# A two-layer decoder on 8 cores: logit weights by TensorE, keys and values first, transfers on two queues, leaky pass on ScalarE, inputs added in PSUM

## The chip, the cores and the metric

The program runs on the 8 cores of one Trainium2 chip, on all of them at once. Cores 2b and 2b+1 work on batch element b; each computes both tiles of 128 rows as long as later stages need them, and at the end one half of the rows. No data goes from core to core. The metric is the device time of one execution in microseconds (us), that of the slowest core. The engines of a core are TensorE (PE; its weight loads are PEld), VectorE (DVE), ScalarE (ACT), GpSimd (POOL) and SyncE (SP), which issues transfers.

## The reference

```python
x = LN(x + linear_attention(x, Wq, Wk, Wv, Wo))       # feature map elu(.)+1
x = LN(x + gat(ctx, adj=x))                           # two graph layers, 8 heads
x = LN(x + swiglu(x, ternary(w1), ternary(w3), ternary(w2)))
x = LN(x + causal_rope_attention(x))
x = LN(x + latent_cross_attention(x, ctx))
x = LN(x + moe_top2(x))                               # 8 experts

def gat_layer(x, adj, W, a_self, a_neigh, b):
    feat = einsum('nf,hfo->hno', x, W)
    e = (feat·a_self)[:, :, None] + (feat·a_neigh)[:, None, :]
    e = leaky_relu(e, 0.2) + -1e10 * (1 - adj)
    return elu(softmax(e) @ feat + b)
```

Each batch element has 256 rows of 256 numbers and a context of 256 rows of 64. The "adjacency" of the graph layers is x after the first norm, so the graph softmax can't start before that norm. All is fp32.

## The kernel before

Every engine has one instruction stream, written out by hand and stage by stage; waits are on semaphores, and the order in the code is the order on the engine.

**Stage A** is the linear attention. SP issues all loads in one queue (`load`, L271; L274 to L300). TensorE makes q (L349), then keys and values (L356), each for both tiles. VectorE first waits for `sel` and spreads it into `sel_r`, the 0/1 matrix that TensorE later uses to broadcast rows (L1085), then makes the feature maps together with ScalarE: max(x,0) (L1091), exp (L831, L834), min(exp,1)+max (L1095). TensorE sums keys times values (L367); VectorE masks that (L1099); TensorE forms numerator and denominator (L378); VectorE divides (L1105 to L1108); TensorE transposes (L325) and projects (L394). `residual` (L1062) adds x on VectorE into `R` and takes the statistics, POOL makes the inverse deviation (L1350), and VectorE scales (L1080). From X the mask of the graph layers is made (L1120).

POOL makes the graph layers' logit weights, W times a_self and a_neigh summed in each head (`gat_weights`, L1359), into columns beside `wg0` and `wg1`. TensorE makes the two logit rows of each node from them (`node_rows`, L406) and the node features (L419).

**Stage B** is the graph layers, l = 0 and 1; a unit n is one head of one layer (16). For each: TensorE adds the two logit rows into a 256x256 matrix, held as 128x512 (`edge_sums`, L435, L436), ScalarE makes 0.2 of it (`fifth`, L862), VectorE the minimum of both (`leaky`, L1132; signs are turned), then adds the mask and takes the row extreme (`masked_max`, L1139), ScalarE takes the exponential with row sums (L911), VectorE the reciprocal (L1145), POOL divides (L1356), TensorE turns the matrix (`gat_turn`), and ScalarE (odd n) or VectorE (even n) moves it to `ptb` (L818, L1149). When 4 heads are there, `gat_mix` multiplies them with the features (L460); ScalarE and VectorE make the elu (L891, L1155, L1156). In layer 0 the units' edge sums are made ahead, in stage A. Between units TensorE does pieces of weight products for later stages (`fold`, L480 and L487), VectorE ternary weights (L1200, L1201; nine parts), and ScalarE the sums of absolute weights (`weight_abs`, L869; three). `keep_busy` (L330) are matmuls of 512 columns whose result nothing uses; their numbers stand in the `KEEP_BUSY` tables, and those of a table `_B` come ahead of a `gat_turn`.

**Stages C to F** are the ternary feed-forward (L559, L576), causal attention, cross attention and experts, each followed by `residual` and `norm_scale`, a few `keep_busy` and the transposes of X for the next stage.

## Time and profile before

| | |
|---|---|
| median of 2 runs | 196.96 us (196.05 and 197.87) |
| profiled execution | 195.72 us |
| span of its slowest core, 2 | 193.9 us (the others 189.3 to 193.9) |
| mean granted TensorE clock, core 2 | 0.955 of full |
| busy in the span | PE 163.8, DVE 104.2, ACT 87.7, POOL 52.1 us |
| transfers | 20.41 MB, nearly all in the first 100 us |

The span runs from a core's first to its last instruction; the device time holds 1.8 us more. A row of the trace gives start, duration, engine, line of the code, what is written and read, and in brackets the idle time before it and what ended that. An fp32 matmul shows as two records, so four of them are "x8".

### The profile page before, as it was taken

To read this page: it belongs to the slowest core of one execution; us is meant where nothing else is said; L and a number is where in the kernel's file an instruction comes from. 1 tells how busy PE (TensorE), PEld (TensorE's weight loads), DVE (VectorE), ACT (ScalarE), POOL (GpSimd) and SP (SyncE) were. 2 spreads that over 40 slices of the span, in tenths; PEclk is the share of its full clock that TensorE was granted. 3 is DMA by queue.
4 is the path that set the end of the run, shared out by engine and by line. 5 is a ranking of instruction groups with operands and counts; after the bars stand their busy time and mean duration, and the time that the engine had idled before them with its cause. 6 is when DMAs were issued, how large, how long until landed. Compare 5 with 4: busy or idle time off the path is not lost.

```text
span 193.9 us, 2975 instructions; the slowest of 8 cores (189.3 to 193.9 us)
## 1 busy us (share of the span) xinstructions
PE 163.8 (84%) x1010; PEld 120.8 (62%) x1010; DVE 104.2 (54%) x316; ACT 87.7 (45%) x242; POOL 52.1 (27%) x104
## 2 busy tenths in 40 slices
PE   0875993999997798779989988999976899999990
PEld 0524882899576797348776855676764568456660
DVE  0036368959957988772435548663078633521102
ACT  2006264977327997634552138651277420422220
POOL 1049903455301455072003403331023211000001
PEclk9996579589999999999999999999999999999999
DMA  5899999998000501700198700000000000000000
GB/s 119 231 278 311 265 215 223 345 316 326 14 0 0 207 9 25 303 2 3 47 379 237 314 0 2 0 0 3 0 0 2 3 0 0 0 3 0 0 0 27
DMA packets 5475, 20.41 MB, mean 105 GB/s; under 512 B 1237, under 2 KB 2389, under 8 KB 5013
## 3 DMA queue, kind: packets, MB, share of 16 engines
q1 hardware_dynamic: 5461, 20.23, 34.8%
q8 instruction: 8, 0.13, 0.3%
q14 instruction: 6, 0.05, 0.1%
HBM read 20.09 MB, written 0.13 MB: 104 GB/s over the span
## 4 chain that ended last, share of the span: by engine, by line
PE 67%; DVE 13%; ACT 4%; DMA 4%; issue 4%; POOL 4%; SPq 2%; POOLq 0%; DVEq 0%; ACTq 0%
PE bank L325 9%; PE bank L330 9%; PE bank L780 7%; DMA sel<-c_sel_dram 4%; PE bank L795 4%; PE bank L559 3%; PE bank L487 3%; PE bank L480 3%; POOL pb L1356 3%; PE bank L714 2%; PE bank L501 2%; PE bank L460 2%; PE bank L702 2%; PE bank L734 2%; PE bank L654 2%
## 5 line engine op out<-in xcount | busy, mean ns | idle before, releaser
L330 PE MATMUL bank<-sel_r 104*128 104x512 f32 x86 | 28.7, 448 | 0.7 <-ACT WE L818 0.7
L325 PE MATMUL bank<-ident,pb 128*128 128x128 f32 x128 | 20.4, 283 | 6.7 <-POOL pb L1356 2.9
L1356 POOL TENSOR_SCALAR pb<-pb,sum_b 128x256 f32<-128x256 f32 x32 | 17.1, 549 | 28.4 <-DVE sum_b L1145 28.4
L325 PEld LDWEIGHTS bank<-ident,pb 128*128 128x128 f32 x128 | 15.0, 144 | 12.8 <-POOL pb L1356 9.5
L330 PEld LDWEIGHTS bank<-sel_r 104*128 104x128 f32 x86 | 16.2, 202 | 6.3 <-issue 2.8
L1349 POOL TENSOR_SCALAR veps<-mean_var 128x1 f32<-128x1 f32 x9 | 2.2, 240 | 63.1 <-DVE mean_var L1073 63.0
L911 ACT ACTIVATE pb<-nl,nmax_b 128x256 f32<-128x256 f32 x32 | 16.0, 504 | 5.9 <-DVE nmax_b L1139 5.8
L435 PE MATMUL bank<-trow,sel_r 104*128 104x256 f32 x32 | 10.5, 350 | 3.4 <-DVE nl L1132 3.2
L1139 DVE CUSTOM_DVE_ANT_0 nl<-nl,ft_mask 128x256 f32<-128x256 f32 x32 | 12.9, 441 | 0.2
L1132 DVE TENSOR_TENSOR nl<-bank,nl 128x512 f32<-128x512 f32 x16 | 10.9, 684 | 3.3 <-ACT nl L862 3.3
L818 ACT ACTIVATE ptb<-bank 128x512 f32<-128x512 f32 (+1 forms) x20 | 10.1, 505 | 5.2 <-PE bank L325 5.2
L862 ACT ACTIVATE nl<-bank 128x512 f32<-128x512 f32 x16 | 9.1, 589 | 5.2 <-PE bank L436 5.2
L1322 DVE SCALAR_TENSOR_TENSOR ptb<-bank,combine,ptb 128x256 f32<-128x256 f32 x8 | 3.9, 484 | 14.0 <-ACT ptb L1024 14.0
L967 ACT ACTIVATE pb<-fold_qr,nmin_d 128x256 f32<-128x256 f32 x16 | 8.0, 504 | 5.5 <-DVE nmin_d L1247 5.5
L1001 ACT ACTIVATE pb<-bank,nmax_e 128x256 f32<-128x256 f32 x16 | 7.5, 475 | 5.9 <-DVE nmax_e L1281 5.9
L435 PEld LDWEIGHTS bank<-trow,sel_r 104*128 104x128 f32 x32 | 7.1, 223 | 4.3 <-DVE nl L1132 3.6
L1356 POOL TENSOR_SCALAR pb<-pb,sum_e 128x256 f32<-128x256 f32 x8 | 5.1, 637 | 16.9 <-DVE sum_e L1057 16.9
L436 PE MATMUL bank<-sel_r,trow 104*128 104x256 f32 x32 | 9.3, 315 | 0.0
L487 PE MATMUL bank<-fold_b,fold_q 128*128 128x64 f32 x64 | 8.1, 272 | 1.2 <-ACT fold_b L818 1.2
L1024 ACT ACTIVATE ptb<-bank 128x256 f32<-128x256 f32 x8 | 3.0, 381 | 12.9 <-PE bank L780 12.9
L1356 POOL TENSOR_SCALAR pb<-pb,sum_d 128x256 f32<-128x256 f32 x8 | 5.1, 636 | 13.9 <-DVE sum_d L1057 13.9
L487 PEld LDWEIGHTS bank<-fold_b,fold_q 128*128 128x128 f32 x64 | 7.7, 192 | 1.3 <-ACT fold_b L818 1.3
(178 smaller groups left out, 358.4 us busy)
## 6 DMA issues: line engine op xcount, KB each, us to landing
raw<-ffn_dram SPq DMA_DIRECT2D x3, 768.0 KB, 10.6
fold_o<-moe_dram SPq DMA_DIRECT2D x3, 768.0 KB, 7.0
raw<-moe_dram SPq DMA_DIRECT2D x3, 768.0 KB, 8.0
fold_q<-m_q_dram SPq DMA_DIRECT2D x1, 2048.0 KB, 28.2
fold_o<-m_o_dram SPq DMA_DIRECT2D x1, 2048.0 KB, 33.3
fold_kcq<-m_kcq_dram SPq DMA_DIRECT2D x1, 1536.0 KB, 22.8
fold_q<-moe_dram SPq DMA_DIRECT2D x2, 768.0 KB, 5.1
fold_qr<-m_qr_dram SPq DMA_DIRECT2D x1, 768.0 KB, 16.8
```

The costliest lines, as they stand in the source:

```text
L325: return pe.transpose(dst, src, ident[:])
L330: pe.matmul(b[:], sel_r[:, 0, :], sel_r[:, 0:4, :], start=True, stop=True)
L435: pe.matmul(to, sel_r[:, h, :], trow[:, :], start=True, stop=False)
L436: last = pe.matmul(to, trow[:, s * P:(s + 1) * P], sel_r[:, GH + h, :].unsqueeze(1).broadcast_to([TR, TT, P]), start=False, stop=True)
L487: last = pe.matmul(ps[:, j * MR:(j + 1) * MR], mq[:, h, c * P:(c + 1) * P], fold_b[:, h, :], start=True, stop=True)
L780: last = pe.matmul(ps[:], XT[:, c, 0:P], e_in[e][:, c, :], start=(c == 0), stop=(c == DC - 1))
L818: return act.activation(dst, src, ACT.Copy)
L862: act.activation(nl[:, n % GH, :], bank[EDGE_BANKS[n % 3]][:], ACT.Copy, scale=0.2).then_inc(b_fifth, 1)
L911: last = act.activation(pb[:, n % 4, s * S:(s + 1) * S], nl[:, n % GH, s * S:(s + 1) * S], ACT.Exp, bias=nmax_b[:, n % 4, s:s + 1], scale= ...
L1132: dve.tensor_tensor(to, bank[EDGE_BANKS[n % 3]][:], to, ALU.min).then_inc(b_lr, 1)
L1139: last = dve.tensor_tensor_reduce(nl[:, n % GH, s * S:(s + 1) * S], nl[:, n % GH, s * S:(s + 1) * S], mask[:, s, :], 1.0, BIG, ALU.add, AL ...
L1356: last = pool.tensor_scalar(w, w, sums[:, n % 4, s:s + 1], 1.0, ALU.mult, ALU.mult)
```

## The change

Stage A is written anew. Eight small loads go to ScalarE's own queue, at its stream's start; on SP's queue come XT, then the weights of keys and values, then those of q. The logit weights are made by TensorE from transposed graph weights and a block form of a_self and a_neigh, both new inputs (`logit_weights`), and ScalarE copies them; POOL's `gat_weights` and a load of 512 KB broadcast to all partitions are gone, and POOL spreads `sel`. Keys and values are computed ahead of q. `keep_busy` now multiplies an array of ones (`warm`), and nine of them come first of all.

The leaky pass is one instruction of ScalarE with the function Prelu, from PSUM to `nl` (`slopes`); VectorE's `leaky` is gone. The rows carry a factor of 0.2 so that the slope below zero is 5. In layer 0 all eight come ahead of the first exponential, and the three `weight_abs` behind the first three exponentials. In layer 1 ScalarE moves every fourth turned matrix instead of every second. The first `gat_mix` of a layer is taken ahead of the last `gat_turn`.

The residual's addition is a matmul of X with the identity, accumulated into the projection's bank (`add_input`); `R` and VectorE's addition are gone, statistics and scaling read PSUM. In the feed-forward out_scale is multiplied into the hidden values (one VectorE instruction as before). For the graph norm the four last transposes become accumulating matmuls with the identity.

```diff
...
-        FIFTH_AFTER, LEAKY_AFTER = {0: (5, 6), 1: (7,)}, {0: (3, 4), 1: (5, 6), 2: (7,)}
+        LRELU = 0.2
...
-            return n % 2 == 1
+            return n % 2 == 1 if n < GH else n % 4 == 3
...
-        KEEP_BUSY = (6, 8, 11, 14)
-        KEEP_BUSY_B = [8] + [1] * (GH - 1) + [0] * GH
-        KEEP_BUSY_ROWS = (2, 3, 1)
+        KEEP_BUSY_A = (9, 2, 2, 2, 4)
+        KEEP_BUSY = (8, 9, 10, 12)
+        KEEP_BUSY_E = (3, 1)
+        KEEP_BUSY_B = [6] + [1] * (GH - 1) + [0] * (GH - 2) + [2, 2]
+        KEEP_BUSY_ROWS = (4, 4, 2)
...
             load(XT[:], a["x_t"], "xt")
+            load(wa[:, 2 * D:6 * D], a["wa"][:, 2 * D:6 * D], "wkv")
             load(wa[:, 0:2 * D], a["wa"][:, 0:2 * D], "wq")
-            load(wa[:, 2 * D:6 * D], a["wa"][:, 2 * D:6 * D], "wkv")
-            load(ga, a["gat_a"].partition_broadcast(P), "ga")
-            load(wg0[:, 0:GF], a["gat_w0"], "wg0")
-            load(CT[:], a["ctx_t"], "ctxt")
-            load(sel[:], a["c_sel"], "sel")
-            load(block_mask[:], a["c_block"], "block")
-            load(wg1[:, :, 0:GF], a["gat_w1"], "wg1")
+            load(X[:], a["x"], "x")
             load(wa[:, 6 * D:8 * D], a["wa"][:, 6 * D:8 * D], "wo")
-            load(X[:], a["x"], "x")
-            load(ident[:], a["c_ident"], "ident")
-            load(gbias[:], a["gat_b"], "gb")
+            load(mqr, a["m_qr"], "qr")
+            load(mkcq, a["m_kcq"], "mkcq")
             for i, n in enumerate(("ffn1", "ffn3", "ffn2")):
                 load(w_raw[i], a[n], n)
-            load(mqr, a["m_qr"], "qr")
-            load(mkcq, a["m_kcq"], "mkcq")
+            load(wg1[:, :, 0:GF], a["gat_w1"], "wg1")
+            load(wt1, a["gat_w1_t"], "wt1")
...
-                    pe.matmul(b[:], sel_r[:, 0, :], sel_r[:, 0:4, :], start=True, stop=True)
+                    pe.matmul(b[:], warm[:, 0:P], warm[:], start=True, stop=True)
+            def add_input(L, t):
+                pe.wait_ge(x_ready, norm_index(L - 1, t) + 1) if L else None
+                ps = claim(Y_BANKS[L][t], (x_ready, norm_index(L, t) + 1))
+                pe.matmul(ps[:, 0:D], ident[:], X[:, t, :], start=True, stop=False)
...
+                pe.wait_ge(warm_ready, 1)
+                keep_busy(claim(7), KEEP_BUSY_A[0])
                 pe.wait_ge(ld["xt"], 16)
+                pe.wait_ge(ld["wkv"], 16)
+                for t in range(TT):
+                    ps = claim(1 + t, (f_done, 1 + t), (v_done, t + 1))
+                    for c in range(DC):
+                        last = pe.matmul(ps[:], XT[:, c, t * P:(t + 1) * P], wa_kv[:, c, :],
+                                         start=(c == 0), stop=(c == DC - 1))
+                    last.then_inc(kv_ps, 1)
                 pe.wait_ge(ld["wq"], 16)
-                ps = claim(0, (f_done, 1))
+                ps = claim(0, (f_done, 3))
                 for oc in range(DC):
                     for c in range(DC):
                         last = pe.matmul(ps[:, oc * S:(oc + 1) * S], wa_q[:, c, oc * P:(oc + 1) * P], XT[:, c, :],
                                          start=(c == 0), stop=(c == DC - 1))
                 last.then_inc(q_ps, 1)
-                pe.wait_ge(ld["wkv"], 16)
-                for t in range(TT):
-                    ps = claim(1 + t, (f_done, 2 + t), (v_done, t + 1))
-                    for c in range(DC):
-                        last = pe.matmul(ps[:], XT[:, c, t * P:(t + 1) * P], wa_kv[:, c, :],
-                                         start=(c == 0), stop=(c == DC - 1))
-                    last.then_inc(kv_ps, 1)
+                logit_weights(0)
...
                 ps = claim(5, (kvm_done, 1))
+                keep_busy(ps, KEEP_BUSY_A[1])
...
+                    if t == 0:
+                        keep_busy(ps, KEEP_BUSY_A[2])
...
+                pe.wait_ge(ld["x"], 16)
+                for t in range(TT):
+                    add_input(0, t)
                 pe.wait_ge(ld["wo"], 16)
                 for t in range(TT):
                     pe.wait_ge(at_done, t + 1)
-                    ps = claim(Y_BANKS[0][t], (r_done, t + 1))
+                    ps = bank[Y_BANKS[0][t]]
                     for c in range(DC):
                         last = pe.matmul(ps[:, 0:D], at[:, c, t * P:(t + 1) * P], wa_o[:, c, :],
-                                         start=(c == 0), stop=(c == DC - 1))
+                                         start=False, stop=(c == DC - 1))
                     last.then_inc(y_ready, 1)
                 for n in range(2, GH):
+                    if n == 5:
+                        keep_busy(claim(2), KEEP_BUSY_A[4])
                     edge_sums(n)
+            def logit_weights(l):
+                ps = claim(3 + l, (wg_done, l + 1))
+                pe.wait_ge(ld["head_a"], 16)
+                pe.wait_ge(ld[("wt0", "wt1")[l]], 16)
+                for f in range(1 + l):
+                    for c in range(DC):
+                        w = wt1[:, c, f * P:(f + 1) * P] if l else wt0[:, c, :]
+                        last = pe.matmul(ps[0:w.shape[-1], f * 2 * GH:(f + 1) * 2 * GH], w, head_a[:, l, c, :],
+                                         start=(c == 0), stop=(c == DC - 1))
+                last.then_inc(lw_ps, 1)
...
-                        if n == 1:
+                        if n == 4:
                             weight_sums()
-                    gat_mix(2 * l)
+                        if n == 3:
+                            logit_weights(1)
+                        if n == first + 6:
+                            gat_mix(2 * l)
                     keep_busy(claim(2), KEEP_BUSY_ROWS[2])
                     gat_mix(2 * l + 1)
+                for t in range(TT):
+                    add_input(1, t)
...
+                    if m < 2:
+                        keep_busy(ps, KEEP_BUSY_E[m])
...
+                load(wt0, a["gat_w0_t"], "wt0")
+                load(head_a, a["gat_a"], "head_a")
+                load(wg0[:, 0:GF], a["gat_w0"], "wg0")
+                load(CT[:], a["ctx_t"], "ctxt")
+                load(sel[:], a["c_sel"], "sel")
+                load(block_mask[:], a["c_block"], "block")
+                load(ident[:], a["c_ident"], "ident")
+                load(gbias[:], a["gat_b"], "gb")
                 for t in range(TT):
-                    act.wait_ge(f_max, t + 2)
+                    act.wait_ge(f_max, t + 1)
                     act.activation(f_e[:, 1, t * D:(t + 1) * D], bank[1 + t][:, 0:D], ACT.Exp).then_inc(f_exp, 1)
                     copy(vo[:, t, :, 0:P], bank[1 + t][:, D:2 * D].rearrange("p (c n) -> p c n", c=DC)).then_inc(v_done, 1)
-                weight_abs(0)
+                act.wait_ge(f_max, 3)
+                act.activation(f_e[:, 0, :], bank[0][:], ACT.Exp).then_inc(f_exp, 1)
+                logit_weights(0)
...
-                fifth(0)
-                fifth(1)
+                slopes(0)
+                slopes(1)
...
-                weight_abs(1)
-                for n in range(2, 5):
-                    fifth(n)
+                for n in range(2, GH):
+                    slopes(n)
+            def logit_weights(l):
+                act.wait_ge(consts_ready, 1)
+                act.wait_ge(lw_ps, l + 1)
...
-                act.activation(nl[:, n % GH, :], bank[EDGE_BANKS[n % 3]][:], ACT.Copy, scale=0.2).then_inc(b_fifth, 1)
+                act.activation(nl[:, n % GH, :], bank[EDGE_BANKS[n % 3]][:], ACT.Prelu, alpha=1.0 / LRELU).then_inc(b_lr, 1)
...
-                        if n == 1:
-                            weight_abs(2)
+                        if l and k + 2 < GH:
+                            slopes(n + 2)
+                        if n in (0, 1, 2):
+                            weight_abs(n)
...
-                    node_exp(2 * l)
+                        if n == 4:
+                            logit_weights(1)
+                        if k == GH - 1:
+                            node_exp(2 * l)
...
-                    y = bank[Y_BANKS[L][t]][:, 0:D]
-                    if L == 2:
-                        link(dve.scalar_tensor_tensor(R[:, t, :], y, out_scale[:], X[:, t, :], ALU.mult, ALU.add))
-                    else:
-                        link(dve.tensor_tensor(R[:, t, :], y, X[:, t, :], ALU.add))
-                    dve.sem_inc(r_done, 1)
-                    link(dve.bn_stats(stat6[:, n, :], R[:, t, :]))
+                    link(dve.bn_stats(stat6[:, n, :], bank[Y_BANKS[L][t]][:, 0:D]))
...
-                dve.wait_ge(ld["sel"], 16)
-                dve.tensor_copy(sel_r[:], sel[:].unsqueeze(2).broadcast_to([TR, 2 * GH, P])).then_inc(sel_ready, 1)
-                sources = [(qf[:].rearrange("p a b -> p (a b)"), bank[0][:], f_e[:, 0, :])]
-                sources += [(kf[:, t, :], bank[1 + t][:, 0:D], f_e[:, 1, t * D:(t + 1) * D]) for t in range(TT)]
-                for i, (to, src, _) in enumerate(sources):
-                    dve.wait_ge(kv_ps if i else q_ps, max(i, 1))
+                dve.memset(warm[:].bitcast(F32), 1.0).then_inc(warm_ready, 1)
...
-            def leaky(n):
-                dve.wait_ge(b_fifth, n + 1)
-                to = nl[:, n % GH, :]
-                dve.tensor_tensor(to, bank[EDGE_BANKS[n % 3]][:], to, ALU.min).then_inc(b_lr, 1)
...
-                    node_elu(2 * l)
+                        if k == GH:
+                            node_elu(2 * l)
...
-            gat_weights(0)
-            pool.wait_ge(ld["wg1"], 16)
-            gat_weights(1)
+            pool.wait_ge(ld["sel"], 16)
+            pool.tensor_copy(sel_r[:], sel[:].unsqueeze(2).broadcast_to([TR, 2 * GH, P])).then_inc(sel_ready, 1)
...
```

On TensorE, at the start of the program, before (`wa` the attention's weights, XT the input transposed, `pte` of the change the transposed graph weights):

```order
L349 MATMUL bank<-XT,wa 128x256 [waits ld_wq,ld_xt]
L349 MATMUL bank<-XT,wa 128x256 x3
L356 MATMUL bank<-wa,XT 128x512 [waits ld_wkv]
L356 MATMUL bank<-wa,XT 128x512 x3
L367 MATMUL bank<-vo,early 128x136 [waits a_v,a_feat,consts]
L367 MATMUL bank<-vo,early 128x136 [waits a_v,a_feat]
L367 MATMUL bank<-vo,early 128x136 x2
L406 MATMUL bank<-CT,wg 104x256 [waits wg_done,ld_ctxt]
```

The same place now:

```order
L328 MATMUL bank<-warm 128x512 [waits warm_ready]
L328 MATMUL bank<-warm 128x512 x8
L355 MATMUL bank<-wa,XT 128x512 [waits ld_wkv,ld_xt]
L355 MATMUL bank<-wa,XT 128x512 x3
L362 MATMUL bank<-XT,wa 128x256 [waits ld_wq]
L362 MATMUL bank<-XT,wa 128x256 x3
L423 MATMUL bank<-pte 64x16 [waits ld_wt0,ld_head_a]
L423 MATMUL bank<-pte 64x16
L328 MATMUL bank<-warm 128x512 [waits consts]
L328 MATMUL bank<-warm 128x512
L375 MATMUL bank<-vo,early 128x136 [waits a_v,a_feat] x2
```

The first product with data needs XT and the keys' and values' weights, and q's products stand behind it.

On ScalarE, around the first exponentials of the graph layers, before (L862 is `fifth`, L911 the exponential, L869 `weight_abs`):

```order
L862 ACTIVATE nl<-bank 128x512 [waits b_z] x3
L911 ACTIVATE pb,sum_b<-nl,nmax_b 128x256 [waits b_e,ld_gb]
L911 ACTIVATE pb,sum_b<-nl,nmax_b 128x256
L862 ACTIVATE nl<-bank 128x512 [waits b_z] x2
L911 ACTIVATE pb,sum_b<-nl,nmax_b 128x256 [waits b_e]
L911 ACTIVATE pb,sum_b<-nl,nmax_b 128x256
L862 ACTIVATE nl<-bank 128x512 [waits b_z]
L869 ACTIVATE WE,abs_sum<-raw 128x1536 [waits c_abs,ld_ffn2]
```

The same place now (L916 is `slopes`, L965 the exponential, L923 `weight_abs`):

```order
L916 ACTIVATE nl<-bank1 128x512 [waits b_z]
L965 ACTIVATE pb,sum_b<-nl,nmax_b 128x256 [waits b_e,ld_gb]
L965 ACTIVATE pb,sum_b<-nl,nmax_b 128x256
L923 ACTIVATE WE,abs_sum<-raw 128x1536 [waits ld_ffn1]
L965 ACTIVATE pb,sum_b<-nl,nmax_b 128x256 [waits b_e]
L965 ACTIVATE pb,sum_b<-nl,nmax_b 128x256
L923 ACTIVATE WE,abs_sum<-raw 128x1536 [waits c_abs,ld_ffn3]
L965 ACTIVATE pb,sum_b<-nl,nmax_b 128x256 [waits b_e]
L965 ACTIVATE pb,sum_b<-nl,nmax_b 128x256
L923 ACTIVATE WE,abs_sum<-raw 128x1536 [waits c_abs,ld_ffn2]
```

All slopes of layer 0 now stand ahead of exponential 0, and a weight sum between exponentials 0, 1, 2 and 3.

On TensorE, at the end of graph layer 0, before (L325 is the turn, L460 `gat_mix`, L411 the rows of layer 1):

```order
L325 MATMUL bank<-ident,pb 128x128 [waits b_norm]
L325 MATMUL bank<-ident,pb 128x128 x3
L460 MATMUL bank<-ptb,ft_mask 32x256 [waits b_eva,b_ft,b_ev]
L460 MATMUL bank<-ptb,ft_mask 32x256 x7
L330 MATMUL bank<-sel_r 128x512 [waits b_ev]
L460 MATMUL bank<-ptb,ft_mask 32x256 [waits b_eva,b_ev,b_lr]
L460 MATMUL bank<-ptb,ft_mask 32x256 x7
L480 MATMUL bank<-fold_qr,fold_kcq 128x64 x6
```

The same place now:

```order
L486 MATMUL bank<-ptb,ft_mask 32x256 [waits b_eva,b_ft,b_ev,wg_done]
L486 MATMUL bank<-ptb,ft_mask 32x256 x7
L328 MATMUL bank<-warm 128x512 [waits b_eva]
L323 MATMUL bank<-ident,pb 128x128 [waits b_norm]
L323 MATMUL bank<-ident,pb 128x128 x3
L328 MATMUL bank<-warm 128x512 [waits b_ev]
L328 MATMUL bank<-warm 128x512
L486 MATMUL bank<-ptb,ft_mask 32x256 [waits b_eva,b_ev,b_lr]
L486 MATMUL bank<-ptb,ft_mask 32x256 x7
```

Heads 0 to 3 are mixed ahead of the turn of head 7 instead of behind it; two `keep_busy` stand where the mix stood.

## Rows read from the trace of the kernel before

**Rows 1.** Chain of waits: start us, duration us, what, on core 2.

```profile
4.01 8.61 DMA sel<-c_sel_dram
12.64 1.50 DVE sel_r L1085
...
35.97 3.41 PE bank L330 x8
...
43.13 0.44 PE bank L325 x4
...
44.70 0.44 PE bank L325 x4
...
50.35 0.66 PE bank L325 x4
```

**Rows 2.** Timeline 0 to 36 us: start, duration, engine, line, out<-in.

```profile
5.49 3.75 PE L349 MATMUL bank<-XT,wa 128*128 128x256 f32 x8 [5.49 <-DMA wa<-wa_dram]
9.55 3.70 PE L356 MATMUL bank<-wa,XT 128*128 128x512 f32 x8 [0.31 <-DMA wa<-wa_dram]
14.06 1.34 DVE L1091 TENSOR_SCALAR early<-bank 128x512 f32<-128x512 f32 x3
15.40 1.74 DVE L1095 SCALAR_TENSOR_TENSOR early<-early 128x512 f32<-128x512 f32 x3
16.79 2.15 PE L367 MATMUL bank<-vo,early 128*128 128x136 f32 x8 [3.54 <-DVE early L1095]
...
19.84 1.91 PE L419 MATMUL bank<-wg,CT 64*128 64x256 f32 x4
21.68 2.18 PE L378 MATMUL bank<-ptb,early 128*128 128x136 f32 x8
26.58 1.96 PE L394 MATMUL bank<-wa,early 128*128 128x256 f32 x8 [0.15 <-issue]
33.33 0.51 ACT L911 ACTIVATE pb<-nl,nmax_b 128x256 f32<-128x256 f32 x1 [2.71 <-DVE nmax_b L1139]
33.84 0.49 ACT L911 ACTIVATE pb<-nl,nmax_b 128x256 f32<-128x256 f32 x1
```

**Rows 3.** Windows: stretch, length, busy by engine, PEclk (granted clock), DMA share, GB/s.

```profile
5.00:10.00 5.00, 4.20 (x9) 2.82 (x10) 0.00 (x0) 0.00 (x0) 0.00 (x0) 1.00 0.85 233
...
17.00:25.00 8.00, 8.00 (x29) 6.69 (x30) 2.77 (x11) 2.80 (x5) 6.88 (x15) 0.50 1.04 260
40.00:50.00 10.00, 10.00 (x83) 9.33 (x81) 8.25 (x33) 6.85 (x24) 6.62 (x12) 1.00 0.83 296
58.00:75.00 17.00, 14.72 (x122) 14.16 (x122) 14.25 (x52) 15.34 (x47) 6.52 (x14) 1.00 0.18 62
```

**Rows 4.** Groups by line: busy us, mean ns of one | idle before.

```profile
L1132 DVE TENSOR_TENSOR nl<-bank,nl 128x512 f32<-128x512 f32 x16 | 10.9, 684 | 3.3 <-ACT nl L862 3.3
L862 ACT ACTIVATE nl<-bank 128x512 f32<-128x512 f32 x16 | 9.1, 589 | 5.2 <-PE bank L436 5.2
L869 ACT ACTIVATE WE<-raw 128x1536 f32<-128x1536 f32 x3 | 4.4, 1478 | 1.3 <-DMA raw<-ffn_dram 1.3
```

**Rows 5.** Timeline, end of a graph layer: PE at 55 us, VectorE at 77 to 81.

```profile
55.28 1.03 PE L411 MATMUL bank<-ht,wg 128*104 128x256 f32 x4
...
77.44 0.75 DVE L1201 SCALAR_TENSOR_TENSOR raw_r<-raw,half_scale,early 128x512 fp32r<-128x512 f32 x1
...
81.00 0.48 DVE L1156 SCALAR_TENSOR_TENSOR ht<-bank,gbias,g_e 128x256 f32<-128x256 f32 x1
```

**Rows 6.** Timeline from 133 us, the norm between causal and cross attention.

```profile
133.22 0.42 DVE L1070 TENSOR_TENSOR R<-bank,X 128x256 f32<-128x256 f32 x1 [0.79 <-PE bank L679]
...
134.13 2.79 PE L330 MATMUL bank<-sel_r 104*128 104x512 f32 x11
135.44 0.41 DVE L1080 TENSOR_SCALAR X<-R,mean_var,rstd 128x256 f32<-128x256 f32 x1 [1.00 <-POOL rstd L1350]
136.76 0.38 PE L325 MATMUL bank<-ident,X 128*128 128x128 f32 x2
```

136 lines of the change are left out of this document (67 added, 69 removed).

## The prediction

> **What bounds the kernel now.** I read the chain of waits first. For the first 16 us no arithmetic sets the pace: a transfer of 6.5 KB, `sel`, is on the chain for 8.6 us, and after it VectorE's spreading of it for 1.5 us [rows 1]. The timeline shows what stood behind: q's products ended at 9.24 and those of keys and values at 13.25, but VectorE's first pass over them starts at 14.06 [rows 2]. TensorE then idles 3.5 us until 16.79. The windows show the price: from 17 to 25 the granted clock is 0.50, 1.2 GHz instead of 2.4 [rows 3]. Two fp32 products of 256 columns took 1.91 us there (L419), the four of L378 2.18 [rows 2]. The first exponential of the graph layers comes at 33.33. Eight `keep_busy` then cost 3.41 us at the low clock [rows 1], and TensorE is full from 40 to 50 [rows 3]. In layer 1 ScalarE is the fullest engine, 15.34 of 17 us, TensorE has 14.72 and VectorE 14.25 [rows 3]. Behind the graph layers the change touches only norms and fillers.
>
> **First stage.** The first product now waits for XT and the weights of keys and values. Before, these landed at 9.55 with q's 256 KB ahead of them [rows 2]; at 233 GB/s [rows 3] these are 1.1 us, so 8.4 is the early bound. The eight small loads, 365 KB, are 1.6 us at that rate if all pass first: 10.0 is the late one. I take 9.0, as small loads and large ones should both get a part. Nine `keep_busy` at half clock (3.41/8 = 0.43 us each) run from about 1.3 to 5.2, so TensorE idles 3.8 us before the data comes. An idle time of 3.5 us cost it the clock before, so I take half clock at 9.0: in before, too, the first four products took 3.75 us and the same form 1.96 later [rows 2]. Keys and values took 3.70 at full clock; now the first two of four products take 3.70 and the others 1.85; q 1.96. That is 16.5. If the clock were full, it is 14.7.
>
> Behind q come its max, exp and add: half of 1.34, 0.59 (ScalarE on 512 elements), half of 1.74, together 2.1, with hand-overs 2.2 [rows 2, 4]. They hide the product of keys and values, 1.1 at full clock, two `keep_busy` and the logit weights (two products of 16 columns, taken as 0.3, where two of 256 took 1.91 at half clock), 1.9 in all. The rows of layer 0 wait only for ScalarE's small copy; at 18.1 they and the features start, three products of 256 columns at half of 0.96 each, and L378's four take half of 2.18: with hand-overs the numerator is there at 20.8. Before it was 23.86 [rows 2]. **Gain 3.1.**
>
> From there to the first exponential it was 9.47 us. Now: edge sums of two units at full clock 0.95, two `keep_busy` 0.5 (0.25 each by the eleven in 2.79 [rows 6]), transposes 0.45, two `add_input` 0.9 (half of L394's 1.96, for two of its four products), projection 1.96, then edge sums of six units 2.8, four `keep_busy` 1.0 and the last slope 0.6: 9.1. The other arm, the norm, is shorter: statistics, inverse and scaling as before without two additions of 0.42, mask and first maximum end at +7.9. The second arm decides, because all slopes stand ahead of exponential 0. **Gain 0.4**; exponential 0 starts at 29.8. POOL's spreading of `sel` is not shown; between VectorE's 1.5 us and four times that it is hidden, since `sel` is read at 20.8.
>
> **Layer 0.** ScalarE now sets the pace. A pair of exponentials takes 1.0 (33.33 to 34.33), eight 7.8; three `weight_abs` of 1.48 are now all in this stretch, 4.4; two moves and a fold copy of about 0.5 and the copy of layer 1's logit weights, 0.7, make 2.2; reciprocal and POOL's division 1.2. That is 15.6 to the last turn, against 50.35 - 33.33 = 17.0 [rows 1, 2, 4]. TensorE needs 1.57 us for a unit when full (turns at 43.13 and 44.70 [rows 1]) and is no longer full, so its clock must hold with less work. **Gain 1.4.** The last turn is at 45.4.
>
> From that turn to the rows of layer 1 it was 4.93 [rows 1, 5]. Moving the mix of heads 0 to 3 ahead takes 1.0 away, but VectorE has four ternary parts of 1.25 and two elus of 0.8 in the same place and order, and by its sum the second elu ends 4.8 behind the turn. **Gain 0.**
>
> **Layer 1.** Rows to first exponential lose `leaky`: **gain 0.7** [rows 4]. In the loop ScalarE loses one move of 0.5, and TensorE gets the mix, 1.0, and two to four fillers. At the end VectorE's parts 6 and 7 now stand between the first and the second elu, and elu 3 ends 0.8 later behind the last turn than before [rows 5]. I book the loop and its end at nothing. All of VectorE's 10.9 us of `leaky` [rows 4] is thus worth 0.7: VectorE was not what the chain waited for.
>
> **Norms and fillers.** An addition is 0.42, and 0.57 to the next instruction [rows 6]; where there are two tiles, both are on the chain, 1.1. After the graph layers this shortens the norm, but eight `keep_busy` instead of six now end last: 0. Feed-forward: two `add_input` in a full TensorE, -0.9, against 1.1. Causal: its `add_input` costs 0.3 and one filler less gives 0.25; X was ready at 135.85 and the transposes came at 136.76, so the addition was covered by fillers [rows 6]. Cross: two fillers less, +0.5, one `add_input`, -0.2. Experts: -0.4 and +0.6. **Gain 0.7.**
>
> **Sum.** 3.1 + 0.4 + 1.4 + 0.7 + 0.7 = 6.3. Against the profiled execution's 195.72 that is 189.4. The two runs had 196.05 and 197.87, so the profiled one was quick; I forecast 189.9.
>
> **A rule that speaks against two queues.** `sel` waited 8.6 us behind 1.5 MB on one queue [rows 1]. The Trainium skill, page "DMA: Bandwidth & Descriptors", section "Issuing engines are not separate DMA queues", says that transfers of all issuing engines run on the same 16 DMA engines and interleave, and that a second issuer saves only issue time. The trace before has one queue and can't show it. By it the keys' weights would land at the late bound, 10.0, and the forecast would be 190.9; the small loads would still pass those behind which they stood.
>
> **Rivals.**
> The clock holds through the start: if nine `keep_busy` raise it and it stays, q is ready 1.8 us sooner: 188.1. Against it stands the idle 3.8 us.
> The weights come late, at 10.0, by sharing: 190.9.
> TensorE is the bound in layer 1: it had 14.72 of 17 us [rows 3] and gets 1.0 of mix and 1.0 of fillers: 191.9.
> Prelu costs more than a scaled copy. Nothing in the trace has its price; the nearest row is the copy's 589 ns, and an exponential of 256 elements with a pointer operand takes 504 [rows 2, 4], which speaks against a doubling. Doubled, six slopes in layer 0 end 3.3 later and eight in layer 1 add 4.7: 197.9. The page "ScalarE: Activation LUTs" of the Trainium skill, section "Step-by-step: what each stage is for", has the same rate per element for every function, which would leave this rival nothing.
> Slower: TensorE falls to 1.2 GHz in layer 0, now that it works 1.57 of some 1.95 us per unit. Units would then take 3.14, the last turn is at 31 + 1.2 + 7 x 3.14 = 54.2 instead of 45.4, and the time 198.7. It decides from 6.3 us of full-clock work done at half clock. Against it: a full engine got the clock back at 40 [rows 3].
> The small loads landing no sooner, so that the change doesn't do what it says, is the second rival with `sel` at 12.6, which POOL still turns in time.
>
> **Chances.** Forecast 0.44, full clock 0.20, late weights 0.12, layer 1 bound 0.12, more gain than all these 0.04, Prelu 0.04, slower 0.04. The range of 186.8 to 193.2 holds the first four with a us or more at each end and leaves out the rest and their tails. A measurement of this kernel can tell about 2% from no change, here 193.0: faster 0.84 (the first three, most of the fourth, and the fifth), within 2% 0.13, slower 0.03. The forecast's own range is 188.6 to 191.2.
>
> **What would show it.** Keys' products start at 8.4 to 10 and run at half rate for 3.7 us; the numerator ends near 21; exponential 0 starts near 30, right behind the eighth slope; ScalarE has no gaps of note between exponentials 0 and 7; granted clock 1.00 from 17 on; the last turn of layer 0 near 45; rows of layer 1 to its first exponential 4.2 instead of 4.9. Wrong would be a start of the data later than 10.5, a clock of 0.50 anywhere between 20 and 75, or a slope above 0.8 us.

## The result, and the profile after

The change makes the kernel slower by 8.8%: 213.5 us (median of 11 runs, 212.6 to 215.1) against 196.6 (10 runs), ratio 1.088, 95% interval 1.083 to 1.094. The profiled execution took 214.0 us, its cores' spans are 204.3 to 212.2; the rows below are of core 1, the slowest. A ratio, and a time given below for one or two executions, takes only those in which both halves of the chip ran at the same pace.

First the page: busy time, the granted clock in 40 slices (PEclk, in tenths of full), the two queues, the chain by engine.

```profile
span 212.2 us, 3053 instructions; the slowest of 8 cores (204.3 to 212.2 us)
PE 186.7 (88%) x1072; PEld 138.9 (65%) x1072; DVE 92.7 (44%) x293; ACT 86.9 (41%) x243; POOL 44.3 (21%) x85
...
PEclk9999559855555999999999999999999789999999
...
q1 hardware_dynamic: 4752, 19.69, 30.8%
q10 hardware_dynamic: 997, 0.37, 0.9%
...
PE 72%; DMA 10%; ACT 7%; DVE 4%; issue 3%; POOL 2%; ACTq 1%; POOLq 0%
```

VectorE has 11.5 us less to do than before and TensorE is busy for 23 us more. Half of that is `keep_busy`, here called fillers; the page has 86 of them before and 114 now:

```profile
L330 PE MATMUL bank<-sel_r 104*128 104x512 f32 x86 | 28.7, 448 | 0.7 <-ACT WE L818 0.7
```

```profile
L328 PE MATMUL bank<-warm 128*128 128x512 f32 x114 | 40.3, 469 | 4.2 <-DVE warm L1135 1.4
```

But the clock too is at a half, in slices 5, 6 and 9 to 13, which makes old work longer. And a transfer holds a tenth of the chain.

The transfers of ScalarE's queue: size, and us from issue to landing.

```profile
block_mask<-c_block_dram ACTq DMA_DIRECT2D x1, 68.0 KB, 20.6
...
wg<-gat_w_dram ACTq DMA_DIRECT2D x1, 64.0 KB, 8.3
...
ident<-c_ident_dram ACTq DMA_DIRECT2D x1, 64.0 KB, 19.8
```

The chain of waits: start, duration, what. It answers to [rows 1].

```profile
3.67 20.62 DMA block_mask<-c_block_dram
24.32 0.45 DVE ptb L1160
24.82 2.18 PE bank L386 x8
...
36.29 1.58 ACT nl L916 x3
37.87 0.98 ACT pb L965 x4
...
42.98 1.04 PE bank L323 x4
...
46.16 0.85 PE bank L323 x4
```

68 KB are under way for 20.6 us. The numerator (L386) ends at 27.0.

The timeline (columns as in [rows 2]) for exponential 0, the last turn of layer 0, the rows of layer 1 (L436) and its first exponential:

```profile
37.74 0.52 ACT L965 ACTIVATE pb<-nl,nmax_b 128x256 f32<-128x256 f32 x1
...
65.38 1.05 PE L323 MATMUL bank<-ident,pb 128*128 128x128 f32 x4
...
71.26 1.02 PE L436 MATMUL bank<-ht,wg 128*104 128x256 f32 x4
...
75.44 0.51 ACT L965 ACTIVATE pb<-nl,nmax_b 128x256 f32<-128x256 f32 x1 [0.36 <-DVE nmax_b L1190]
```

The first turn (L323) is at 40.48, the next 2.4 us later, and the six others follow at distances of 3.0 to 4.7 us. The timeline for the first products and POOL's spreading of `sel`; then the windows (as in [rows 3]).

```profile
6.50 5.71 PE L355 MATMUL bank<-wa,XT 128*128 128x512 f32 x8 [0.85 <-DMA wa<-wa_dram]
...
12.05 1.89 PE L362 MATMUL bank<-XT,wa 128*128 128x256 f32 x8
...
16.98 1.89 POOL L1428 CAST sel_r<-sel 104x2048 fp32r<-104x2048 f32 x1 [15.57 <-DMA sel<-c_sel_dram]
```

```profile
20.00:25.00 5.00, 0.18 (x1) 0.18 (x2) 0.65 (x2) 0.00 (x0) 0.00 (x0) 0.59 0.96 260
...
45.00:50.00 5.00, 5.00 (x23) 4.64 (x23) 2.73 (x13) 2.64 (x11) 3.14 (x5) 0.50 0.46 156
50.00:55.00 5.00, 4.91 (x23) 4.64 (x22) 0.22 (x2) 3.32 (x12) 0.93 (x2) 0.50 0.00 0
...
75.00:95.00 20.00, 18.17 (x152) 16.16 (x150) 13.67 (x52) 15.62 (x48) 8.40 (x16) 1.00 0.33 107
```

Keys and values start at 6.5, before the forecast's 9.0; from 20 to 25 every engine waits while the transfers run at 260 GB/s. From 45 to 55 TensorE is busy for 9.91 of 10 us, at 1.2 GHz, where before it had 2.4 from 40 on [rows 3].

| to core 1's | forecast | measured |
|---|---|---|
| end of the numerator | 20.8 | 27.0 |
| first exponential | 29.8 | 37.7 |
| last turn of layer 0 | 45.4 | 65.4 |
| rows of layer 1 | 50.3 | 71.3 |
| first exponential of layer 1 | 54.5 | 75.4 |
| end of the span | 188.1 | 212.2 |

Of the 24 us, 8 arise before the first exponential, 12 in layer 0, 4 behind it.

### The profile page after: what moved, and what is told of

The parts are those of the page before. It is cut to its first block, busy times and chain, and to the rows that moved or that the text cites. A ratio compares the mean times of both kernels' runs of the same rounds, so it can differ in the third digit from the quotient of the medians.

```text
span 212.2 us, 3053 instructions; the slowest of 8 cores (204.3 to 212.2 us)
## 1 busy us (share of the span) xinstructions
PE 186.7 (88%) x1072; PEld 138.9 (65%) x1072; DVE 92.7 (44%) x293; ACT 86.9 (41%) x243; POOL 44.3 (21%) x85
## 3 DMA queue, kind: packets, MB, share of 16 engines
q1 hardware_dynamic: 4752, 19.69, 30.8%
## 4 chain that ended last, share of the span: by engine, by line
PE 72%; DMA 10%; ACT 7%; DVE 4%; issue 3%; POOL 2%; ACTq 1%; POOLq 0%
PE bank L328 11%; DMA block_mask<-c_block_dram 10%; PE bank L323 10%; PE bank L812 7%; PE bank L506 5%; PE bank L825 3%; PE bank L589 3%; PE bank L486 3%; PE bank L513 3%; PE bank L744 3%; PE bank L766 2%; PE bank L334 2%; POOL pb L1406 2%; PE bank L527 2%; PE bank L732 2%
## 5 line engine op out<-in xcount | busy, mean ns | idle before, releaser
L328 PE MATMUL bank<-warm 128*128 128x512 f32 x114 | 40.3, 469 | 4.2 <-DVE warm L1135 1.4
L328 PEld LDWEIGHTS bank<-warm 128*128 128x128 f32 x114 | 22.3, 213 | 11.4 <-issue 2.7
L323 PE MATMUL bank<-ident,pb 128*128 128x128 f32 x128 | 23.2, 311 | 5.0 <-POOL pb L1406 2.6
L1406 POOL TENSOR_SCALAR pb<-pb,sum_b 128x256 f32<-128x256 f32 x32 | 18.7, 597 | 36.9 <-DVE sum_b L1196 36.8
L323 PEld LDWEIGHTS bank<-ident,pb 128*128 128x128 f32 x128 | 17.1, 159 | 12.5 <-POOL pb L1406 6.2
L965 ACT ACTIVATE pb<-nl,nmax_b 128x256 f32<-128x256 f32 x32 | 15.9, 504 | 1.6 <-DVE nmax_b L1190 1.6
L916 ACT ACTIVATE nl<-bank 128x512 f32<-128x512 f32 x16 | 9.0, 594 | 15.8 <-PE bank L462 15.8
L1190 DVE CUSTOM_DVE_ANT_0 nl<-nl,ft_mask 128x256 f32<-128x256 f32 x32 | 12.9, 445 | 3.2 <-ACT nl L916 3.2
L506 PE MATMUL bank<-fold_qr,fold_kcq 96*128 96x64 f32 x64 | 12.9, 372 | 0.6 <-DVE out_scale L1241 0.6
L506 PEld LDWEIGHTS bank<-fold_qr,fold_kcq 96*128 96x128 f32 x64 | 12.4, 288 | 1.3 <-DVE out_scale L1241 0.7
L849 ACT ACTIVATE ptb<-bank 128x512 f32<-128x512 f32 (+1 forms) x18 | 8.9, 494 | 3.9 <-PE bank L323 3.8
L1123 DVE BATCH_NORM_STATS2 stat<-bank 128x6 f32<-128x256 f32 x9 | 3.8, 425 | 13.3 <-PE bank L407 4.8
L386 PE MATMUL bank<-ptb,early 128*128 128x136 f32 x8 | 2.2, 454 | 7.5 <-DVE ptb L1160 7.5
```

The costliest lines, as they stand in the source:

```text
L323: return pe.transpose(dst, src, ident[:])
L328: pe.matmul(b[:], warm[:, 0:P], warm[:], start=True, stop=True)
L506: last = pe.matmul(ps[:, (h % 8) * MR:(h % 8 + 1) * MR], mkcq[:, q, h, :], mqr[:, q, h, :], start=(q == 0), stop=(q == 1))
L849: return act.activation(dst, src, ACT.Copy)
L916: act.activation(nl[:, n % GH, :], bank[EDGE_BANKS[n % 3]][:], ACT.Prelu, alpha=1.0 / LRELU).then_inc(b_lr, 1)
L965: last = act.activation(pb[:, n % 4, s * S:(s + 1) * S], nl[:, n % GH, s * S:(s + 1) * S], ACT.Exp, bias=nmax_b[:, n % 4, s:s + 1], scale= ...
```

## The experiments

Unit, exponential and turn n are those of head n; a pass is a `weight_abs`, a filler a `keep_busy`. The diffs show the lines that matter; each expectation names all that a kernel has.

**The start.** Theory A: the small loads take turns with SP's megabytes. Two kernels say so from two sides. One has all small loads on SP's queue, ahead of the large ones that can wait:

```diff
             load(wa[:, 0:2 * D], a["wa"][:, 0:2 * D], "wq")
+            load(wt0, a["gat_w0_t"], "wt0")
+            load(head_a, a["gat_a"], "head_a")
...
+            load(block_mask[:], a["c_block"], "block")
+            load(ident[:], a["c_ident"], "ident")
+            load(gbias[:], a["gat_b"], "gb")
             load(X[:], a["x"], "x")
```

> The changed kernel with the eight small loads on SP's queue, directly behind XT, wkv and wq, and none on ScalarE's queue. Theory A, two separate faults: block_mask and ident, which landed 20 us after their issue, now land by 10 to 13 us; the numerator's part ends at 19 to 22 (it ended at 27.0, and at 23.86 before the change), exp 0 starts at 30 to 33 (37.7), but layer 0 still runs at a granted clock of 0.50, with 25 to 28 us from exp 0 to its last turn: 205 to 208 us in all. Rival B, the late start alone cost the clock: with the start early again the clock is 1.00 from 45 us on, layer 0 takes 15 to 18 us, and the kernel 190 to 196. Rival C, queue order is harmless: exp 0 stays at 37 and the time at 213.

204.8 us, ratio 1.046 (1.031 to 1.062). The other leaves them on ScalarE's queue and holds SP's further loads back:

```diff
             load(wa[:, 0:2 * D], a["wa"][:, 0:2 * D], "wq")
+            for n in ("ident", "gb"):
+                sp.wait_ge(ld[n], 16)
             load(X[:], a["x"], "x")
```

> The changed kernel with SP made to wait, behind XT, wkv and wq, until ident and gbias have landed, before it issues its further loads; the eight small loads stay on ScalarE's queue. Theory A (the small loads took turns with SP's megabytes on the same engines): block_mask and ident land at 9 to 13 us instead of 24, exp 0 is at 30 to 33, layer 0 still at half clock, 204 to 208 us. Rival G (ScalarE's queue is itself slow, about 2 us or more a load one after the other): block_mask still lands later than 18 us, and the time is 209 or more.

205.6 us, ratio 1.050 (1.043 to 1.058). The transfer in the first kernel, then in the second:

```profile
block_mask<-c_block_dram SPq DMA_DIRECT2D x1, 68.0 KB, 5.6
```

```profile
block_mask<-c_block_dram ACTq DMA_DIRECT2D x1, 68.0 KB, 6.3
```

So it is neither the queue nor the size, but what runs beside it. That costs 8 to 9 us of the 213.5. Exponential 0 comes at 24.7 to 30.2 by core in the two, earlier than I expected. In both, layer 0 stays at half clock, on core 1 of the first from 31.8 to 59.1: two separate faults.

**What takes the clock.** First a rival: the fillers' ones instead of the zeros and ones of `sel_r`.

```diff
-                keep_busy(ps, KEEP_BUSY_B[n])
+                for _ in range(KEEP_BUSY_B[n]):
+                    pe.matmul(ps[:], sel_r[:, 0, :], sel_r[:, 0:4, :], start=True, stop=True)
```

> The changed kernel with the fillers ahead of layer 0's turns multiplying sel_r (mostly zeros, as before the change) in place of the array of ones, the count and all else untouched. Theory A: what the fillers multiply is of no account, clock and time stay, 212 to 214. Rival D (the ones draw the current that makes the throttle grant 0.50): the clock is higher than 0.50 between 45 and 65 us and the time falls towards 203.

212.8 us, ratio 1.087 (1.078 to 1.096), as the changed kernel. It is not the data of these fillers.

Then fillers, without and with the early start:

```diff
-        KEEP_BUSY_B = [6] + [1] * (GH - 1) + [0] * (GH - 2) + [2, 2]
+        KEEP_BUSY_B = [6] + [3] * (GH - 1) + [0] * (GH - 2) + [2, 2]
```

> The changed kernel with KEEP_BUSY_B = [6] + [3] * 7 for layer 0 in place of [6] + [1] * 7: two more fillers ahead of each of the turns 1 to 7, the start untouched. Theory A (layer 0's units are thin for TensorE when ScalarE sets their pace, and the clock falls there): the clock holds at 1.00 through most of 45 to 65 us, layer 0 takes 17 to 19 us of the 27.8 it took, and the kernel 202 to 206. Rival B (the clock was lost ahead of layer 0, in the wait for block_mask): it is still 0.50 up to 60 us, and 14 fillers at half rate, 0.43 each, make layer 0 longer: 214 to 220.

> The changed kernel with both edits: the eight small loads on SP's queue behind the keys' and values' weights, and two more fillers ahead of each of layer 0's turns 1 to 7. Theory A: start as in the first run (exp 0 at 30 to 33) and layer 0 at 1.00 in 17 to 19 us: 194 to 199, so the two repairs add up. Rival B (the start alone decides the clock): no better than the first run, and worse by up to 2 us of fillers.

Medians 215.6 (lowest 204.4) and 207.4 (lowest 206.2). Theory A's time came in one execution of the first in four, and in none of the second. Within one execution of the first, cores 5 and 6 have spans of 202.0 and 198.9 at mean clocks of 0.99 and 0.98, cores 1, 2 and 7 have 212.1 to 215.0 at 0.91 to 0.92. The same instructions, and the clock stays low for long on some cores only.

Next I took the gap ahead of the first turn for the cause, 1.89 us idle behind six fillers, and closed it, with the early start and without:

```diff
-        KEEP_BUSY_B = [6] + [1] * (GH - 1) + [0] * (GH - 2) + [2, 2]
+        KEEP_BUSY_B = [14] + [1] * (GH - 1) + [0] * (GH - 2) + [2, 2]
```

> The changed kernel with the small loads on SP's queue (as in the first run) and KEEP_BUSY_B[0] = 14 in place of 6: eight more fillers between the edge sums and layer 0's first turn, where TensorE stood idle for 1.89 us at the full clock before the clock fell. Theory A (that gap drops the clock, and nothing in the thin units raises it again): the fillers take 3.1 us at 0.22 each, end as pb is ready, the clock stays at 1.00 through layer 0, whose turns then take 16 to 18 us instead of 27: 193 to 197 us. Rival E (layer 0's own units are too thin to keep the clock, whatever leads into them): it falls to 0.50 two or three units later, 202 to 206.

> The changed kernel with only KEEP_BUSY_B[0] = 14, the loads as the change has them. Theory A: exp 0 stays at 37 to 38 (late small loads), layer 0 runs at 1.00: 202 to 205. Rival E: 211 to 215.

204.3 us, ratio 1.043 (1.035 to 1.050), and 213.0 us, 1.090 (1.082 to 1.098). Theory A missed both. The timeline of TensorE in the second kernel, core 1, shows the next gaps (in brackets: idle time and who ended it):

```profile
39.08 0.66 PE L323 MATMUL bank<-ident,pb 128*128 128x128 f32 x4
...
41.51 0.66 PE L323 MATMUL bank<-ident,pb 128*128 128x128 f32 x4 [0.64 <-POOL pb L1406]
...
44.10 0.66 PE L323 MATMUL bank<-ident,pb 128*128 128x128 f32 x4 [0.45 <-POOL pb L1406]
...
46.28 0.66 PE L328 MATMUL bank<-warm 128*128 128x512 f32 x1 [0.69 <-ACT ptb L849]
46.75 1.05 PE L323 MATMUL bank<-ident,pb 128*128 128x128 f32 x4
```

The units follow each other in 2.4 to 2.7 us, the pace of ScalarE with its passes of 1.48; TensorE idles 0.45 to 0.7 in each, and behind 46.28 the turn takes 1.05 instead of 0.66: half clock. That is theory H, tested by cutting the passes to a twenty-fourth, which leaves out most of the sums behind the feed-forward's scales:

```diff
-                act.activation(abs_w, w_raw[i], ACT.Abs, accum_out=abs_sum[:, i:i + 1])\
+                act.activation(abs_w[:, 0:64], w_raw[i][:, 0:64], ACT.Abs, accum_out=abs_sum[:, i:i + 1])\
```

> The changed kernel with KEEP_BUSY_B[0] = 14 (as in the run at 213.0) and weight_abs over 64 of the 1536 columns of each matrix, so that the three passes of 1.48 us between the exponentials of layer 0 take about 0.1 each (left out: most of the sums behind the feed-forward's scales). Theory H (ScalarE paces units 0 to 3 at 2.46 us where TensorE has 1.6 to 1.8 us of work; TensorE idles 0.2 to 0.7 us in each and the clock falls; at half clock a unit costs TensorE 3.0 us, it is never idle, and nothing in it raises the clock): without the three passes the units take 1.6 to 1.8 us, the clock stays at 1.00, and the kernel takes 199 to 203 us. Rival I (the units are too thin with their many narrow matmuls, idle or not): the clock falls all the same, 209 to 213.

204.2 us, 9 less than with the passes and 1 above theory H's range; core 1 in windows, then its exponential 0 and last turn of layer 0:

```profile
40.00:60.00 20.00, 18.25 (x150) 15.12 (x149) 14.67 (x46) 9.51 (x34) 8.26 (x14) 1.00 0.33 126
60.00:75.00 15.00, 14.11 (x108) 12.89 (x107) 9.64 (x41) 12.87 (x39) 6.52 (x12) 1.00 0.20 71
```

```profile
36.80 0.52 ACT L965 ACTIVATE pb<-nl,nmax_b 128x256 f32<-128x256 f32 x1
...
54.15 0.60 PE L323 MATMUL bank<-ident,pb 128*128 128x128 f32 x4
```

On this core and three others the layer's matmuls hold the clock; the other four dip to a half for 3 to 7 us, where with the passes every core had it for 10 us or more. That speaks for theory H, not quite as far as it went. The 9 us are not the clock alone: turns 0 to 3, up to which both kernels have the full clock, take 2.9 us less without the passes (39.55 to 44.31 against 39.08 to 46.75). And exponential 0 to the last turn takes 17.4 us here at full clock and with next to no passes, where I had forecast 15.6 with them.

Does the kernel before owe its speed to its fillers? In that kernel:

```diff
-        KEEP_BUSY_B = [8] + [1] * (GH - 1) + [0] * GH
+        KEEP_BUSY_B = [2] + [1] * (GH - 1) + [0] * GH
```

> The kernel before with KEEP_BUSY_B[0] = 2 in place of 8. There the clock is at 0.50 when layer 0 begins, and rises only behind the eight fillers, which take 3.41 us at half rate. Theory A (a long unbroken stretch of TensorE work raises the clock; the units of layer 0 do not): with two fillers it stays at 0.50 for 10 us and more of layer 0, 201 to 207 us. Rival F (the new order of the work is what holds the clock down): the old units raise the clock by themselves, 195 to 198.

211.9 us, ratio 1.084 (1.066 to 1.102), above theory A's range: as much as the change loses, from six fillers taken out of the old kernel. Core 1:

```profile
40.00:50.00 10.00, 10.00 (x44) 9.27 (x44) 4.23 (x25) 4.19 (x14) 5.25 (x9) 0.50 0.82 297
50.00:60.00 10.00, 10.00 (x53) 7.85 (x51) 6.13 (x11) 2.82 (x8) 1.52 (x2) 0.50 0.01 5
```

TensorE is busy for 20 of 20 us and stays at 1.2 GHz, from 32.9 to 60.2 in all. In the kernel before, the clock rose at 40.0, behind the eight fillers [rows 1]; here the units, with one filler each, ran for 20 us and more without a rise. And most cores lose it a second time, in layer 1, core 1 from 77 to 94: that is why the time is above my range.

And the change's passes alone, in the kernel before:

```diff
-                weight_abs(0)
                 node_rows(0)
...
-                weight_abs(1)
                 for n in range(2, 5):
...
-                        if n == 1:
-                            weight_abs(2)
+                        if n in (0, 1, 2):
+                            weight_abs(n)
```

> The kernel before with its three weight_abs passes moved to behind the exponentials of units 0, 1 and 2 of layer 0, as the change has them (weight_sums behind turn 4), and nothing else. Theory H: the clock, just raised by the eight fillers, falls again in the units 1 to 4, and layer 0 takes 24 to 28 us in place of 17: 203 to 210 us. Rival F (something else of the change lowers the clock: fillers of ones, the new rows, the residual in PSUM): 195 to 200.

208.3 to 211.4 us, at and above the upper end of my range, and not for my reason. Core 0 in windows:

```profile
40.00:65.00 25.00, 21.69 (x169) 17.89 (x169) 17.94 (x57) 15.35 (x45) 8.65 (x14) 1.00 0.35 120
65.00:70.00 5.00, 3.85 (x35) 3.70 (x34) 4.95 (x19) 4.73 (x16) 2.22 (x5) 1.00 0.38 136
70.00:80.00 10.00, 10.00 (x52) 10.00 (x52) 5.63 (x21) 6.67 (x22) 3.37 (x8) 0.54 0.10 38
```

Layer 0 keeps its clock, here and on six other cores, with TensorE busy for 0.87 of the time; it falls at 70, in layer 1, behind two waits of 1.12 and 1.15 us. So the passes alone do not take layer 0's clock in the old kernel: if they take it in the changed one, as the run without them suggests, it is together with something else of the change, and what that is was not separated. The unchanged kernel's core 0 has the same two waits (1.12 and 1.16) and keeps the clock. All eight cores of this run lose it in layer 1, none of the unchanged kernel's does, and these runs do not show why.

**Closing the gaps.** Fillers in the first four turns, with the early start:

```diff
+        KEEP_BUSY_B = [14, 12, 5, 5, 1, 1, 1, 1] + [0] * (GH - 2) + [2, 2]
```

> The changed kernel with the small loads on SP's queue and KEEP_BUSY_B = [14, 12, 5, 5, 1, 1, 1, 1]: fillers of 0.22 us in the gaps of the first four turns, weight_abs where the change put it. Theory H: TensorE has no gap left, the clock stays at 1.00 through layer 0, and the fillers lie in ScalarE's time: 194 to 198 us. Rival I: the clock falls later in the layer, 201 to 206.

199.3 us, in one execution: above my range, because of three cores. Core 3, the wait and the windows around it, then core 0 with the same wait:

```profile
44.18 1.10 PE L514 MATMUL bank<-fold_qr,fold_kcq 96*128 96x64 f32 x8 [0.58 <-DVE out_scale L1241]
```

```profile
42.00:45.00 3.00, 2.42 (x21) 2.26 (x21) 1.49 (x10) 2.97 (x12) 1.17 (x2) 1.00 0.93 366
45.00:52.00 7.00, 6.73 (x37) 4.56 (x36) 3.22 (x9) 1.42 (x6) 2.69 (x4) 0.53 0.10 26
```

```profile
41.06 1.10 PE L514 MATMUL bank<-fold_qr,fold_kcq 96*128 96x64 f32 x8 [0.58 <-DVE out_scale L1241]
```

```profile
45.00:52.00 7.00, 5.87 (x56) 3.85 (x46) 5.64 (x12) 2.03 (x4) 0.51 (x1) 1.00 0.30 104
```

One keeps its clock and has a span of 191.3, the other loses it and has 197.5. Of these 6.2 us the clock cost 3: core 3 was 3.2 behind at exponential 0 already (28.6 against 25.4).

The next kernels move the passes. With two of them in stage A, where before they were:

```diff
+                weight_abs(0)
+                for n in range(2, 5):
+                    slopes(n)
+                weight_abs(1)
+                for n in range(5, GH):
...
-                        if n in (0, 1, 2):
-                            weight_abs(n)
+                        if n == 3:
+                            weight_abs(2)
```

> The changed kernel with the small loads on SP's queue, ffn1 and ffn3 loaded ahead of mqr and mkcq, weight_abs(0) behind the context's copies, weight_abs(1) behind slopes(4), weight_abs(2) behind the exponential of unit 3, and KEEP_BUSY_B = [12, 3, 3, 1, 1, 1, 1, 1]. Theory H: with one pass of 1.66 us in the layer in place of three the clock holds, exp 0 is at 26 to 29, layer 0 takes 16 to 18: 189 to 193 us, faster than before. Rival J (the early start runs into the DMA: the folds' operands land later than the units want them): exp 0 early, but the first units wait for loads, the clock falls in the gap, 197 to 204.

203.9 and 204.6 us, not theory H's. Core 4 held the clock and needs 193.5; on cores 0 and 6, which start earliest, the fold's operand lands late (TensorE waits 1.32 and 2.98 us), as on core 2 (1.28): rival J. But cores 1, 3, 5 and 7, without that wait, lost the clock too, behind 0.58 us for out_scale, which core 4 waited as well.

Then with the passes one unit later, the sums ahead of turn 4 behind four fillers, and VectorE's `weight_scales` one unit earlier:

```diff
-                        if n in (0, 1, 2):
-                            weight_abs(n)
+                        if n in (1, 2, 3):
+                            weight_abs(n - 1)
...
+                        if n == 4:
+                            weight_sums()
                         gat_turn(n)
-                        if n == 4:
-                            weight_sums()
```

> The changed kernel with the small loads on SP's queue and every lull of layer 0 closed: KEEP_BUSY_B = [15, 1, 4, 4, 1, 1, 1, 1], weight_abs behind the exponentials of units 1, 2 and 3 in place of 0, 1 and 2, four fillers ahead of weight_sums, weight_sums ahead of turn 4 and VectorE's weight_scales one unit earlier, so that no product waits 0.58 us for out_scale. Theory H (any lull of half a microsecond there is a gamble, lost on 3 of 8 cores in the run before at 199.3): all cores keep 1.00 from 15 to 60 us, exp 0 of the latest core at 28.5, 28 to 29 us from there to exp 8 (26.8 in the kernel before, 30.7 in the run with fillers alone), the rest as measured: 191 to 195 us. Rival K (moving the gaps moves the fall): some cores still at 0.50 for 5 us and more, 197 to 202.

The second kernel is that one with VectorE's addition in place of `add_input` behind the graph layers and in the feed-forward:

```diff
-                    add_input(2, t)
...
+                        link(dve.tensor_tensor(R[:, t, :], bank[Y_BANKS[L][t]][:, 0:D], X[:, t, :], ALU.add))
```

> The same kernel with the residual of layers 1 and 2 added by VectorE again, as before the change, and not by four matmuls of 128x256 in each stage's PSUM bank. Theory L (TensorE is never idle there, so add_input(1) and add_input(2) cost their whole 1.13 us each, and VectorE's 0.54 us saved behind the last product is less): the gated layer's end and the feed-forward are 1.0 to 2.0 us shorter together, 189.5 to 194 us. Rival M (as forecast, the two cancel): the same time as the kernel beside it within 0.5 us.

Ratios 1.040 (1.031 to 1.048) and 1.036 (1.031 to 1.042), with 203.1 to 205.1 and 202.7 to 204.4 us above every range I had given. Rival K: in closing some gaps I had made two others, and in the two traces one of sixteen cores kept its clock. The second kernel, core 1:

```profile
38.16 1.19 PE L336 MATMUL bank<-warm 128*128 128x512 f32 x4 [1.38 <-ACT ptb L857]
...
46.03 0.57 PE L336 MATMUL bank<-warm 128*128 128x512 f32 x1 [1.72 <-ACT ptb L857]
```

For the residuals I compare stages between fillers on cores at full clock. Layer 1's last exponential to the norm's fillers: 12.73 us with `add_input(1)`, 12.45 without (10.81 before the change). From there to the causal stage's fillers 18.95 with `add_input(2)`, 18.1 without (18.22 before), and VectorE's addition gives back 0.5 of that behind them: between my two theories, 0.6 us in all.

With passes behind units 3 and 4, one in stage A, and then `gat_mix` in either place:

```diff
-                        if n == first + 6:
-                            gat_mix(2 * l)
+                    gat_mix(2 * l)
                     keep_busy(claim(2), KEEP_BUSY_ROWS[2])
```

> A version that keeps what the change won and closes the lulls another way. Against the changed kernel: small loads on SP's queue; loads in the order ffn1, mqr, mkcq, ffn3, ffn2; weight_abs(0) behind the context's copies, the other two behind the exponentials of units 3 and 4; weight_sums ahead of turn 4, weight_scales one unit earlier; KEEP_BUSY_B = [19, 3, 2, 1, 1, 1, 1, 1]; gat_mix(2l) behind turn 7 again as before the change; the feed-forward's residual on VectorE again. Theory H with the prices measured so far: exp 0 of the latest core at 28.7, 26.5 to 27.5 us to exp 8, 12.9 to exp 15, 8.9 to the end of the gated layers, 19.5 for the feed-forward, then 87.4 as in the changed kernel, in all 188 to 192 us if every core keeps its clock. Rival K (the lulls only move): some cores lose it for 5 to 15 us, 196 to 203.

> The same with gat_mix(2l) ahead of turn 7 of its layer, where the change put it. Theory N (turn 7 then stands behind a bank whose copy comes late: TensorE waited 1.08 us there in layer 0 and 0.94 in layer 1): exp 7 to exp 8 takes 14.0 us in place of 13.2, exp 15 to the end of the layer 10.0 in place of 8.7, 1.5 to 2.5 us more than the kernel beside it, 190 to 194. Rival O (the order of the two products is of no account): the same time within 0.5 us.

195.8 us, level with before and above theory H's range, and 198.5, in one execution. Exponential 15 to the fillers is 11.52 us with `gat_mix` behind the layer's last turn and 12.72 ahead of it: its place cost 1.2 us (theory N). But six of the first kernel's eight cores waited 1.72 us at turn 5, since VectorE stood still for the sums (2.87 us on core 0). Four of the six lost the clock there, cores 0 and 7 kept it, and cores 1 and 6 had lost it earlier. The next expectation says that all cores had this wait, which is wrong.

```diff
-                        if n == 5:
+                        if n == 6:
                             weight_scales()
```

> The version at 195.8 us (small loads on SP's queue, other places for the passes, gat_mix and the feed-forward's residual as before the change) with weight_scales on VectorE one unit later again, behind unit 6's maxima and unit 5's reciprocals. There it waited 2.87 us for the sums at unit 5, so that exp 6, the copy of turn 3 behind it on ScalarE, and with that turn 5 came late: TensorE idled 1.72 us on every core, and six of eight lost the clock for 3 to 12 us behind it. Theory H: the lull is gone, all cores stay at 1.00 through layer 0, the latest core needs 25.5 to 26.5 us from exp 0 (28.5 to 29) to exp 8: 189 to 193 us, 2 to 3% below the kernel before. Rival K (the next lull, the move of turn 3 or 6, takes over): 195 to 199.

> The same with KEEP_BUSY_B = [19, 3, 2, 2, 2, 3, 3, 3] in place of [19, 3, 2, 1, 1, 1, 1, 1]: eight fillers more in the second half of layer 0. Theory H: where no lull is left they are pure cost, 8 times 0.22 or 1.7 us more than the kernel beside it; where small lulls are left they are free or buy the clock on the last cores, and the time is the same or 1 to 3 us lower.

The first had 195.2 us at best, rival K's range. In its trace five cores kept the clock through layer 0. Of the four that start earliest, cores 0 and 2 lost it behind waits of 1.21 and 1.23 us for ScalarE's copy, core 5 behind 0.46, and core 7 kept it with the same wait of 1.23. With eight fillers more **192.3 to 193.5 us, ratio 0.985 (0.976 to 0.994)**, and not one core falls in the two layers. Core 1, and the spans:

```profile
30.00:45.00 15.00, 14.71 (x105) 13.09 (x104) 9.26 (x43) 12.22 (x38) 8.77 (x15) 1.00 1.01 327
45.00:60.00 15.00, 14.77 (x111) 11.42 (x111) 9.48 (x27) 6.35 (x18) 2.07 (x4) 1.00 0.06 20
```

```profile
core 1: 190.9 us, clock 0.987
...
core 6: 188.2 us, clock 1.000
```

The eight fillers, 1.7 us of work, cost 1.0 to 1.2 us from exponential 0 to 8 on four cores that had the clock anyway (core 1: 28.0 for 27.0), and the slowest core still ends 3.6 sooner (190.9 for 194.5). So this version is 1.5% faster than the kernel before, in three executions of eight. The median of all eight is 202.2 us, against 197.3 for the kernel before beside it, and why was not tried.

## Why the prediction was wrong

I forecast 189.9 and faster with 0.84. By its steps:

**Arrival of the weights, 9.0:** wrong to the good, 6.5. The half rate came as forecast: the single products of keys and values take 1.06 us up to 10.1 and 0.59 from 10.8, in all 5.71 for my 5.55. The clock then stays at 1.00 up to 20.9.

**"Small loads and large ones should both get a part": the first step that failed.** I weighed the sharing only for what it does to the large loads (1.0 us). It was the small ones that paid: `sel` at 16.98 instead of 12.6, `block_mask` at 24.3. By the rows, q10's 997 packets are 62 on each of 16 engines; a packet of q1 is on average 19.69 MB / 4752 = 4.1 KB, and at 206 GB/s, the mean from 5 to 20 us, one of these takes an engine 0.32 us. If each small packet waits for one large one, that is an estimate of 20 us; measured 20.6. The trace can be counted too: from 15 to 25 us q10 had 259 packets and q1 261. The Trainium skill, page "DMA: Bandwidth & Descriptors", section "Queues, rings and completion order", states it so: the engines take turns between queue rows by packets. The trace agrees; I had used the page's section on issuers alone, and missed that a turn by packets favours the queue with the large ones. The gain of 3.1 was a loss of 3.1 (27.0 against 23.86 [rows 2]).

**Numerator to exponential 0, 9.1:** 10.7, as the steps up to the projection ran at half clock behind the idle 7.5 us (0.50 from 20.9 to 31.1). With the small loads early (the run at 204.3) exponential 0 comes at 25.5 to 30.2 by core, so 29.8 was about the latest core's. The order of work and Prelu (594 ns for a slope, 589 for the copy) did what was said.

**Layer 0, "its clock must hold with less work": the second step that failed, and the dearer.** 27.6 us for 15.6. The rival was there, with place and mechanism ("Units would then take 3.14"; three of the seven distances between turns are 3.0 us), and I gave it 0.04 because "a full engine got the clock back at 40". That reading was false: TensorE was as full in the run with six of the eight fillers taken out, and the clock stayed low. I had also counted ScalarE's 1.95 us per unit as a mean; with the three passes in the first units it is 2.45 there, and the gaps of TensorE come together. The rival itself was too low, 23.2 us: three distances are 4.2 to 4.7, with layer 1's logit weights, the sums and the first mix in them.

The sum was short even without the clock: 17.4 us on core 1 of the run with next to no passes, 21.8 on core 0 of the run at 199.3, which has passes and many fillers, both at full clock throughout. I had added up ScalarE alone. In the later units TensorE had new pieces, 0.96 us of logit weights and 1.07 of mix, and two waits, 0.58 for out_scale and 1.08 for a copy. So at least 1.8 of the 12.0 us are not the clock's.

**Turn to rows, gain 0:** at full clock 4.8 against 4.93 (core 0 of the run at 199.3), right; 5.9 on core 1 of the changed kernel, whose clock rose only at 68.6. **Rows to exponential 8:** 4.2 (71.26 to 75.44), as forecast.

**Layer 1 "at nothing":** two errors that hide each other in part. Exponentials 8 to 15 take 12.9 instead of 13.55, a gain of 0.65; from there to the norm's fillers 12.7 instead of 10.8, a loss of 1.9, of which 1.2 is `gat_mix` ahead of the last turn, which I booked as work moved for free. Nothing then covers the copy behind that turn, and TensorE waits 0.94 us for it.

**Norms and fillers, gain 0.7:** at full clock the feed-forward lost 0.7 and causal 0.4, cross and experts gained 0.3 and 0.5: together -0.3. Each was right to within a microsecond, the sum's sign was not. On core 1 the clock also fell from 167.6 to 171.0, and cross attention lost 1.1 instead.

**The sum.** Of the 24 us too many, 8 to 9 are the loads. Another 9 went when the passes were cut short, clock and the passes' own time together; the rest is layer 0's short sum and some 4 us behind that layer, of which `gat_mix` is 1.2. The last version takes 192.3 to 193.5, about the upper end of my range, but that does not bear the forecast out: its layer 0 takes 18.2 us on core 1 where I had 15.6, and it has other fillers, `gat_mix` and the feed-forward's addition where they were before, and the passes in new places.

## What to carry to other kernels

Put a small load that the chain needs on the queue of the large ones, ahead of those that can wait. On a second queue it got one packet's turn for each large packet here, and 68 KB took 20.6 us instead of 5.6. Where TensorE is thin, read the clock beside its busy time. Before taking work from it, or slowing the engine that feeds it, ask what it did when the clock last rose and whether that still runs, and price a fall at twice TensorE's time for the stage (units of 1.57 us took 3.0 here), not as a tail. Add up every engine's work in a stage, not that of the fullest alone. And read every core: identical streams lost the clock on three cores of eight.

## What was unexpected of the hardware

TensorE busy for 20 of 20 us stayed at 1.2 GHz. The clock fell behind waits of 0.5 to 1.9 us and not behind the same waits on other cores: at the same 0.58 us core 3 lost it and core 0 did not. And the queue with the small loads moved 0.21 MB from 5 to 20 us, 14 GB/s of the 206 that all moved, with about as many packets as the other from 15 us on.
